# DeepFM scoring: two columns of one tile's direct rows fetched by SyncE, one transfer a row, in place of two gathers on GpSimd

**Profiler page.** How to read it: one execution, slowest core, us unless ns; L and a number is a source line. 1 busy time by engine, 2 the same in 40 slices (tenths; PEclk the granted TensorE clock), 3 DMA queues, 4 the chain that set the end, 5 groups by cost and what they waited for, 6 DMA issues and landing times.

```text
span 150.3 us, 1756 instructions
## 1 busy us (share of the span) xinstructions
PE 80.2 (53%) x444; PEld 56.9 (38%) x444; DVE 114.0 (76%) x414; ACT 32.6 (22%) x73; POOL 106.7 (71%) x124
## 2 busy tenths in 40 slices
PE   0010000020330300079999999998999399998451
PEld 0000000020220200068776667756676176775121
DVE  4899999999999992997478969895987298651230
ACT  3000000000000000021334443353435232343321
POOL 7677777777777777777777777777777777777400
PEclk9999999999999999999999999999999968999855
DMA  3242111111111111111111111111111111111100
GB/s 83 26 88 35 16 14 14 16 14 14 14 14 14 14 14 18 14 18 14 14 14 14 16 18 14 14 16 14 14 14 18 14 16 14 18 14 14 14 4 2
DMA packets 6671, 2.75 MB, mean 18 GB/s; under 512 B 4764, under 2 KB 6636, under 8 KB 6658
## 3 DMA queue, kind: packets, MB, share of 16 engines
q0 software_dynamic: 3488, 1.85, 12.3%
q1 hardware_dynamic: 2338, 0.75, 2.1%
q10 hardware_dynamic: 832, 0.01, 0.3%
HBM read 2.59 MB, written 0.01 MB: 17 GB/s over the span
## 4 chain that ended last, share of the span: by engine, by line
POOL 43%; DVE 32%; issue 16%; DMA 3%; PE 2%; POOLq 1%; ACT 1%; DVEq 0%
POOL pool L361 23%; POOL direct L361 19%; DVE to_slot L561 9%; DVE moved L565 3%; DVE rests L442 3%; DMA idx<-in_r_idx 2%; DMA direct<-in_rows,direct_row 2%; DVE top_place L438 1%; DVE top_key L438 1%; DVE sums L559 1%; POOLq L123 1%; DVE left_wide L459 1%; DVE got_field_i L585 1%; DVE so_far L490 1%; PE xt L815 1%
## 5 line engine op out<-in xcount | busy, mean ns | idle before, releaser
L361 POOL DMA_INDIRECT direct<-in_rows,direct_row x64 | 61.1, 954 | 19.9 <-issue 19.2
L361 POOL DMA_INDIRECT pool<-in_rows,pool_row x45 | 42.5, 945 | 13.7 <-issue 13.4
L927 ACT COPY x<-xt 114x512 f32<-114x512 f32 (+2 forms) x36 | 19.0, 527 | 79.1 <-PE xt L815 58.2
L823 PE MATMUL xt<-to_sample,pool 128*114 128x256 f32 x106 | 29.1, 397 | 0.0
L860 PE MATMUL sums<-x,w_win 114*82 114x256 f32 x106 | 27.3, 378 | 0.0
L711 DVE TENSOR_SCALAR to_sample<-tables,sample 128x256 f32<-128x256 f32 x53 | 25.1, 474 | 0.0
L823 PEld LDWEIGHTS xt<-to_sample,pool 128*114 128x114 f32 x106 | 18.1, 181 | 6.4 <-issue 2.9
L860 PEld LDWEIGHTS sums<-x,w_win 114*82 114x82 f32 x106 | 15.8, 151 | 5.8
L815 PE MATMUL xt<-ident,direct_wide 128*114 128x128 f32 x32 | 7.2, 356 | 19.4 <-DVE direct_wide L746 17.6
L709 DVE TENSOR_SCALAR tables<-tables,got_field 128x6 f32<-128x6 f32 x53 | 11.8, 222 | 5.3 <-issue 2.8
L561 DVE TENSOR_TENSOR to_slot<-slot_i,tables 128x3072 bf16<-128x3072 uint32 x4 | 13.4, 3341 | 0.0
(11 more groups left out here) (132 smaller groups left out, 110.7 us busy)
## 6 DMA issues: line engine op xcount, KB each, us to landing
direct<-in_rows,direct_row POOLq DMA_INDIRECT x64, 2.4
pool<-in_rows,pool_row POOLq DMA_INDIRECT x45, 2.4
w_win<-in_W SPq DMA_DIRECT2D x17, 24.0 KB
idx<-in_r_idx SPq DMA_DIRECT2D x1, 208.0 KB, 2.8
w_rows<-in_W SPq DMA_DIRECT2D x1, 88.0 KB
w<-in_W ACTq DMA_DIRECT2D x1, 8.0 KB, 2.8
w<-in_W ACTq DMA_DIRECT2D x1, 0.1 KB, 2.6
b1c<-in_b ACTq DMA_DIRECT2D x1, 0.2 KB, 2.2
```

Source lines behind the costliest of these rows:

```text
L361: nc.gpsimd.indirect_dma_start(out=rows, out_offset=None, in_=rows_dram, in_offset=bass.IndirectOffsetOnAxis(ap=numbers, axis=0)).then_inc ...
L823: last = nc.tensor.matmul(xt[k % 2][0:X_ROWS, j * SPAN:(j + 1) * SPAN], lhsT=pool[:, v, TURN], rhs=to_sample[:, m % AHEAD, j, :], start=Tr ...
L927: nc.scalar.copy(x[k % 2][0:rows, 0:width], xt[k % 2][0:rows, 0:width]).then_inc(x_kept, 1)
```

**Old kernel.**

| what | value |
|---|---|
| time, median of 3 | 151.97 us (151.93 to 152.01) |
| the profiled execution's own time | 152.08 us |
| its span | 150.3 us |
| GpSimd (POOL) busy | 106.7 us, 71% |
| VectorE (DVE) busy | 114.0 us, 76% |
| TensorE matmuls (PE) busy | 80.2 us, 53% |
| ScalarE (ACT) busy | 32.6 us, 22% |
| the 64 direct gathers | 61.1 us busy, 19.9 us between them |
| the 45 column gathers | 42.5 us busy, 13.7 us between them |
| packets on the queue that SyncE issues on (q1) | 2338, 0.75 MB, 2.1% of the DMA engines' time |
| mean granted TensorE clock | 0.961 |

**Computes.**

```python
linear_term = fm_bias + lin_w[f_ix, idx].sum(axis=1)
e = fm_emb[f_ix, idx]                      # 2048 x 26 x 16
s = e.sum(axis=1)
fm_out = linear_term + 0.5 * ((s * s).sum(axis=-1) - (e * e).sum(axis=(1, 2)))
d = dnn_emb[f_ix, idx].reshape(B, F * E)   # 2048 x 416
h = relu(d @ W1 + b1)                      # 64
h = relu(h @ W2 + b2)                      # 32
dnn_out = (h @ W3 + b3)[:, 0]
return sigmoid((stack([fm_out, dnn_out], axis=1) @ Wf + bf)[:, 0])
```

**Change tried.** Fields 0 and 1 of the direct fields of tile 14 are left out of GpSimd's list. Their 256 row numbers are laid on one partition by two small transfers. SyncE then loads them into registers, 16 at a time, and issues for each number one transfer of one row (132 bytes) from the address that the register gives. Each of the two columns has a semaphore of its own, to which each of its 128 transfers adds 16. VectorE and ScalarE wait for these two beside tile 14's remaining gathers.

```diff
+    SINGLES = [(TILES - 2, 0), (TILES - 2, 1)]
+    BATCH = 16
...
     FETCHES += [("direct", TILES - 1, i) for i in range(DIRECT)]
+    FETCHES = [(kind, n, i) for kind, n, i in FETCHES if (n, i) not in SINGLES or kind == "column"]
...
+        single_row = sb("single_row", [1, len(SINGLES) * P], U32)
...
+        single_made = [sem(f"single_made{j}") for j in range(len(SINGLES))]
+        single_landed = [sem(f"single_landed{j}") for j in range(len(SINGLES))]
...
+        def await_direct(engine, t):
+            singles = [j for j, (tile, i) in enumerate(SINGLES) if tile == t]
+            engine.wait_ge(direct_landed[t], 16 * (DIRECT - len(singles)))
+            for j in singles:
+                engine.wait_ge(single_landed[j], 16 * P)
...
+            sp.wait_ge(direct_made, 2)
+            for j, (t, i) in enumerate(SINGLES):
+                sp.dma_start(single_row[:, j * P:(j + 1) * P], direct_row[:, t, i:i + 1]).then_inc(single_made[j], 16)
+            numbers = [sp.alloc_register(f"number{b}") for b in range(BATCH)]
+            for j, (t, i) in enumerate(SINGLES):
+                sp.wait_ge(single_made[j], 16)
+                for first in range(0, P, BATCH):
+                    sp.load(numbers, single_row[:, j * P + first:j * P + first + BATCH])
+                    for b in range(BATCH):
+                        sp.dma_start(direct[first + b:first + b + 1, t, i, :],
+                                     rows_dram[bass.ds(sp.snap(numbers[b]), 1), :]).then_inc(single_landed[j], 16)
...
-                    dve.wait_ge(direct_landed[t + i], 16 * DIRECT)
+                    await_direct(dve, t + i)
...
-                        act.wait_ge(direct_landed[t + j], 16 * DIRECT)
+                        await_direct(act, t + j)
```

**Forecast.** The prediction took GpSimd's row of gathers to bound the kernel: 151.97 - 1.1 = 150.9 us, with up to 1 us more off should TensorE's last chain run at the higher clock. It forecast 150.8 us, range 149.7 to 155.0.

**Outcome.** Change in run time: +4.0%.

| | before | after |
|---|---|---|
| time, median of 4 | 151.99 us (151.93 to 152.13) | 158.16 us (157.96 to 158.32) |
| ratio, 95% interval | | 1.0402 [1.0389, 1.0415] |
| span of the profiled execution | 150.3 us | 156.5 us |
| last gather starts (GpSimd), us | 140.16 | 137.54 |
| SyncE's 256 rows, first issue to end of the last, us | | 15.38 to 143.42 |

The account below looks back on a forecast made before the run.

Parts of the forecast that it names:

- GpSimd's gathers bound the kernel: GpSimd's row of gathers, one every 1.24 us: two fewer let tile 15's rows land 2.5 us earlier, at about 140.1.
- only 1.1 us reach the result: Tail: tile 15's unit must follow tile 14's, so its transposes start near 142.3, not 143.46, taking 1.1 us off.
- The matmuls of the last chain may run at the higher clock: TensorE's last chain: should less idling give the higher clock, up to 1 us more comes off.
- has to be through by about 136: SyncE, free at 11.85 with numbers near 15, must issue 256 rows by about 136, each within 0.47 us.
- The end of the rows forecast from these figures: SyncE's 256 rows at 0.4 to 0.45 us each end between 117 and 132, in time but not by much.
- A row takes 0.4 to 0.45 us in all: SyncE's row loop: near 0.35 us for a single-row transfer plus some register work, 0.4 to 0.45 in all.
- The allowance of 0.47: SyncE's row loop: the 0.47 us each row may take for all 256 to be issued by about 136.
- The way to the other side: SyncE's register-addressed transfers cost 0.5 us each, last issued at 143, landing 145.4: about 159.8 us; slower by over 0.2%: 0.33.

**Why the prediction was wrong.**

The change lost 6.2 us (151.99 to 158.16) because SyncE issued its 256 register-addressed rows at 0.50 us each, from 15.4 to 143.4, so that tile 14's rows were there at 144.7 instead of 137.7, and the last two units of work ran behind that. With the 256 rows replaced by two bulk transfers the kernel took 149.86 us against 152.12 us; with SyncE's rows started 5.45 us sooner, 151.70 us; with only one of the two columns moved, 150.82 us. With all gathers kept and the 256 rows issued besides, into a tile that no engine reads, it took 152.12 us, the same as before.

- *GpSimd's gathers bound the kernel, every 1.24 us, and two fewer let tile 15's rows come 2.5 us sooner.* Right: the last gather started at 137.54 in place of 140.16.
- *Of this only 1.1 us reach the result, as tile 15's unit follows tile 14's, with its transposes from near 142.3.* Right for the store: with the bulk transfers the transposes started at 142.28 and the store at 146.61, 1.16 us sooner. Too small for the time, which fell by 2.26 us (1.86 us in the profiled execution). The prediction took the store for the end of the kernel; the end was the drain with which GpSimd's part closes, over at 150.1, while SyncE was through with the store at 149.4. One more gather, whose rows no computing engine reads, made the kernel before 1.29 us slower with the store where it was, which shows it.
- *The matmuls of the last chain may run at the higher clock.* They didn't in any of the eight traces: TensorE's last chain ran at a granted clock of 0.50, the lower level. After the change tile 14's chain did too, behind 8.56 us of idling; but with the rows started sooner it did so behind a gap of only 1.52 us. So it is not shown that the long wait was needed for it. Two repeats with the bulk transfers, 149.56 and 149.28 us, had a higher mean clock (0.982 and 0.975 against 0.964), as this step would have it; they have no trace.
- *SyncE is free at 11.85, has the numbers near 15, and has to be through by about 136, so a row may take 0.47 us.* Right: the first row went at 15.38, and with a start at 9.93 and an end at 136.70 the loss was gone. The end of the rows forecast from these figures, 117 to 132, is a little too wide: 256 rows at 0.40 to 0.45 us from 15.4 end between 118 and 131.
- *A row takes 0.4 to 0.45 us in all, near 0.35 for the transfer plus some register work.* This is the step that failed. The transfer took less, 0.225 us, but registers, loads and gaps took more, and the sum was 0.500. From fixed addresses, without register work, a row took 0.297 us and the kernel 150.28 us. The 16 loads of 16 registers, 1.23 us each, weren't counted on their own; they come to 19.6 us, more than the 7 us by which the rows were late. The allowance of 0.47 lay within 5% of the estimate's upper end, so a small error in the price of a row turned the sign.
- *The way to the other side: 0.5 us a row, the last issued at 143, landed at 145.4, 159.8 us.* This is what happened: 0.50 us a row, the last issued at 143.2 and landed at 144.7, and 158.16 us. Its sum put the rows' lateness (7.8 us; 145.4 less 137.69 is 7.7) in full on the end. In fact tile 14's unit also ran 1.7 us longer, tile 15's rows and sums were no longer waited for (1.3 us less), and 0.7 us less lay behind the store; that these terms, which the sum left out, nearly cancel is luck. It deserved more than a chance of one in three, since the only price of a series of transfers on SyncE, 0.475 us each, was already beyond the allowance.

On the price of a load, the Trainium skill ("DMA: Bandwidth & Descriptors", section "Latency and other measured facts") puts the floor of a `tensor_load` at about 600 ns. The trace agrees with it as a floor: 16 registers took 1.23 us.

The same page of the Trainium skill, section "Issuing engines are not separate DMA queues", says that issuing from several engines saves only the sequencer's time, usually small beside the transfer. Here the sequencer's time was the whole matter: 128 us for 256 rows of 132 bytes, with the last one landed 1.5 us after its issue began.

**What to carry to other kernels.**

Work moved to an idle engine has a deadline: divide the time until its first reader by the number of items, price an item with its register loads and the gaps between instructions, and move only what fits with room to spare; here one column fitted (150.82 us) and two did not (158.16 us). Price a loop of short instructions by the pitch from one item to the next, not by the longest instruction in it. And before valuing a relief near the end, look at what every engine does at the block's end: the last store isn't always what the kernel waits for.

**What was not expected of the hardware.**

- GpSimd's closing drain ended 9.8 to 10.0 us after the start of its last indirect gather, in all eight traces (among them last gathers at 137.51, 138.81, 140.16 and 141.26, and drains' ends at 147.3, 148.6, 150.1 and 151.2), though these rows land 2.4 us after their issue. What it does in that time the traces don't show.
- SyncE's transfer of one row of 132 bytes is issued in 0.225 us, about half of the 0.426 us (median) of the 96-row weight transfers in the same kernel; from fixed addresses back to back they follow each other every 0.297 us, the weight transfers every 0.475 us. 256 of them beside 109 gathers lengthened neither the gathers nor their landing.
